# Placing a small network's matmuls singly between the matmuls of a large product

**Trace summary.** One profiled execution on the slowest core, in us unless ns is written; L12 is line 12 of the kernel. 1 busy time (PEld: TensorE's weight loads), 2 busy tenths in 40 slices (PEclk: granted clock), 3 DMA queues, 4 the chain that ended last, 5 costly groups with the idle time before them and its releaser, 6 DMA issues.

```text
span 411.6 us, 5178 instructions
## 1 busy us (share of the span) xinstructions
PE 404.5 (98%) x1781; PEld 331.9 (81%) x1781; DVE 257.7 (63%) x411; ACT 200.7 (49%) x243; POOL 15.0 (4%) x24
## 2 busy tenths in 40 slices
PE   8999999999999999999999999999999999999994
PEld 6888888888888888888888888888888888888883
DVE  4988776368562876619665396644866368663364
ACT  5875654455444544445543455435654355344121
POOL 1005300000000000000000000000000000000000
PEclk9999999999999999999999999999999999999999
DMA  7997675348443584425844277441964339541000
GB/s 275 401 401 305 210 266 193 104 138 300 166 152 105 167 297 152 153 102 181 286 135 152 87 219 265 153 153 51 307 199 142 141 100 301 187 153 51 2 26 25
DMA packets 23033, 74.12 MB, mean 180 GB/s; under 512 B 2608, under 2 KB 4016, under 8 KB 23024
## 3 DMA queue, kind: packets, MB, share of 16 engines
q1 hardware_dynamic: 21888, 71.65, 51.1%
q0 software_dynamic: 560, 1.84, 1.3%
q10 hardware_dynamic: 576, 0.52, 0.4%
HBM read 71.90 MB, written 2.10 MB: 180 GB/s over the span
## 4 chain that ended last, share of the span: by engine, by line
PE 96%; DMA 1%; DVE 1%; ACTq 0%; ACT 0%; issue 0%; DVEq 0%
PE acc L310 28%; PE acc L311 27%; PE acc L312 27%; PE mlp L338 3%; PE mlp L336 3%; PE mlp L337 2%; DMA x_in<-x 1%; PE merged L338 1%; PE merged L336 1%; PE merged L337 1%; PE turned L351 1%; PE acc L323 1%; PE acc L326 1%; PE acc L330 1%; PE spare L365 0%; ACTq L204 0%
## 5 line engine op out<-in xcount | busy, mean ns | idle before, releaser
L310 PE MATMUL acc<-a_hi,x_hi 128*128 128x512 f32 x496 | 194.1, 391 | 0.0
L311 PE MATMUL acc<-a_hi,x_lo 128*128 128x512 f32 x496 | 193.6, 390 | 0.0
L312 PE MATMUL acc<-a_lo,x_hi 128*128 128x512 f32 x496 | 193.1, 389 | 0.0
L576 DVE TENSOR_TENSOR a_lo<-a_in,a_hi 128x1024 fp32r<-128x1024 f32 x124 | 151.8, 1236 | 58.8 <-ACT a_hi L458 57.3
L458 ACT CAST a_hi<-a_in 128x1024 fp32r<-128x1024 f32 x124 | 127.7, 1047 | 32.6 <-DMA a_in<-adj_t 27.8
L312 PEld LDWEIGHTS acc<-a_lo,x_hi 128*128 128x128 f32 x496 | 93.1, 188 | 20.0
L310 PEld LDWEIGHTS acc<-a_hi,x_hi 128*128 128x128 f32 x496 | 93.1, 188 | 19.8
L311 PEld LDWEIGHTS acc<-a_hi,x_lo 128*128 128x128 f32 x496 | 93.1, 188 | 19.7
L478 ACT ACTIVATE h<-mlp,params_sb 128x512 f32<-128x512 f32 x44 | 30.2, 687 | 87.7 <-PE mlp L338 87.7
L581 DVE CAST h_hi<-h 128x512 fp32r<-128x512 f32 x59 | 25.1, 426 | 60.5 <-ACT h L478 53.5
L585 DVE TENSOR_TENSOR h_lo<-h,h_hi 128x512 fp32r<-128x512 f32 x59 | 40.8, 692 | 2.0
(11 more groups left out here) (76 smaller groups left out, 169.1 us busy)
## 6 DMA issues: line engine op xcount, KB each, us to landing
a_in<-adj_t SPq DMA_DIRECT2D x124, 512.0 KB, 3.9
a_in<-adj_t SPq DMA_DIRECT2D x8, 256.0 KB, 5.6
out<-normed POOLq DMA_DIRECT2D x7, 256.0 KB, 3.5
x_sb<-x SPq DMA_DIRECT2D x6, 256.0 KB, 6.2
x_in<-x SPq DMA_DIRECT2D x6, 256.0 KB, 5.8
w_in<-wts SPq DMA_DIRECT2D x1, 512.0 KB, 7.5
x_sb<-x ACTq DMA_DIRECT2D x2, 128.0 KB, 4.6
x_in<-x ACTq DMA_DIRECT2D x2, 128.0 KB, 5.0
```

What stands on the lines that cost most here:

```text
L310: nc.tensor.matmul(acc[b][:, :], xh, ah, start=(t == 0), stop=False)
L311: nc.tensor.matmul(acc[b][:, :], xl, ah, start=False, stop=False)
L312: last = nc.tensor.matmul(acc[b][:, :], xh, al, start=False, stop=(t == T - 1))
L576: nc.vector.tensor_tensor(a_lo[:, s, :], a_in[:, g % LOADS, :], a_hi[:, s, :].bitcast(F32), ALU.subtract).then_inc(a_lo_ready, 1)
```

**Old kernel.**

| what | value |
|---|---|
| median of 3 runs | 413.61 us (413.04 to 414.23) |
| the profiled execution's own time | 413.28 us |
| its span in the trace | 411.6 us |
| TensorE matmul, busy | 404.5 us (98%) |
| VectorE, busy | 257.7 us (63%) |
| ScalarE, busy | 200.7 us (49%) |
| granted TensorE clock, mean | 0.998 of full speed |

**Computes.**

```python
def _cxin_conv(x, a, eps, W, b):
    ax = a @ x                          # a: 4096 x 4096, x: 4096 x 128
    h = ax + (1.0 + eps[0]) * ax
    for i in range(3):
        h = jax.nn.relu(h @ W[i].T + b[i])
    return h
out1 = _cxin_conv(x1, adj, eps1, W1, b1)
out2 = _cxin_conv(x2, adj, eps2, W2, b2)
merged = jnp.concatenate((out1, out2), axis=1)
return layernorm(x1 + merged @ Wm.T + bm)
```

**Patch.** Each layer's three matmuls stand one by one: the first behind the first tile of the first branch's group, the second behind its second tile, the third behind the first tile of the second branch's group, so that where the second branch runs three accumulation matmuls lie between any two. The wait for h is divided: the first matmul waits for h_hi, the third for h_lo. The first half of the merge is spread over step 9 and the second over step 10. The transposes move from the end of step 11 to step 12, at the third place.

```diff
-            def accumulate(b, c, g):
+            def accumulate(b, c, g, behind_slot=lambda u: None):
...
                     last = nc.tensor.matmul(acc[b][:, :], xh, al, start=False, stop=(t == T - 1))
+                    if u < GSLOTS - 1:
+                        behind_slot(u)
                 return last
...
+            def spread(bank, k, b, m, n, part, start, stop):
+
+                if part == 0:
+                    pe.wait_ge(h_hi_ready[b], count(m, STAGES, n))
+                    return nc.tensor.matmul(bank[:, :], w_hi[:, k, :], h_hi[:, b, :], start=start, stop=False)
+                if part == 1:
+                    return nc.tensor.matmul(bank[:, :], w_lo[:, k, :], h_hi[:, b, :], start=False, stop=False)
+                pe.wait_ge(h_lo_ready[b], count(m, STAGES, n))
+                return nc.tensor.matmul(bank[:, :], w_hi[:, k, :], h_lo[:, b, :], start=False, stop=stop)
...
-            def mlp_step(m, s):
+            def mlp_part(m, s, part):
 
                 if 2 <= s < 2 + 2 * LAYERS:
-                    layer((s - 2) % 2, m, (s - 2) // 2)
-                if s == 9:
-                    merge(0, m)
-                    merge(1, m)
-                if s == 11:
+                    b, l = (s - 2) % 2, (s - 2) // 2
+                    done = spread(mlp[b], b * LAYERS + l, b, m, l, part, True, True)
+                    if part == 2:
+                        done.then_inc(layer_done[b], 1)
+                if s in (9, 10):
+                    b = s - 9
+                    done = spread(merged, 2 * LAYERS + b, b, m, LAYERS, part, b == 0, b == 1)
+                    if (b, part) == (1, 2):
+                        done.then_inc(merge_done, 1)
+                if s == 12 and part == 2:
                     turn(m)
...
-                    last = accumulate(0, c, s)
+                    def first_part(u):
+                        if m is not None:
+                            mlp_part(m, s, 0)
+
+                    def last_part(u):
+                        if m is not None:
+                            mlp_part(m, s, 2)
+
+                    last = accumulate(0, c, s, first_part)
                     if s == GROUPS - 1:
                         last.then_inc(acc1_done, 1)
+                    if m is not None:
+                        mlp_part(m, s, 1)
+                    if behind > s - lags[s]:
+                        last_part(0)
                     while behind <= s - lags[s]:
-                        accumulate(1, c, behind).then_inc(group_used, 1)
+                        accumulate(1, c, behind, last_part).then_inc(group_used, 1)
                         behind += 1
-                    if m is not None:
-                        mlp_step(m, s)
```

**Predicted.** The prediction took TensorE to bound the kernel where the change acts. The 413.6 us before, plus 7.8 us for six waits and 0 for the matmuls' pace, gave 421.4 us, range 417.5 to 424.5.

**After the run.** New time over old: 1.0169, so slower.

The changed kernel took 420.54 us (median of 5 runs, 420.46 to 421.03) against 413.61 us before, a median of 5 runs as well: ratio 1.0169, 95% interval 1.0158 to 1.018. It is slower by 1.7%. The span in the trace grew from 411.6 to 418.9 us, at the same instruction count; the mean granted clock is 0.997 of full speed (0.998 before), and TensorE's busy share fell only from 98% to 97%.

What follows compares the result with a forecast made beforehand.

Steps and rivals of the forecast that it cites:

- The direction and the place: Before TensorE's step 14: VectorE's chain, shifted 2.05 us against 0.84 us slack, makes TensorE wait in six passes; slower, chance 0.89.
- The size of the wait: At TensorE's step 14: about 1.2 us standing, 1.3 with semaphore and refilling, six times in the loop, 7.8 us.
- The pace of the spread matmuls: At six layers and one merge per pass: spreading saves at most 2.0 us in seven passes or loses as much; entered 0.
- The time by which step 12's a_lo is early: At step 12, after ScalarE's copy 13, held back by the later merge: a_lo still ready some 0.3 us before it is asked for.
- The other side: At step 14 and the spread matmuls: VectorE's shifted chain still fits and the slow pace goes altogether, ending at 411.6 us.

**Why the prediction was right, and which terms were off.**

The main cause of the loss is the move of the four transposes from the end of step 11 to a place nine matmuls into step 12. VectorE takes its work in order, and the residual add that waits for the transposes stands ahead of the last two a_lo subtractions (the low parts of the adjacency's tiles), which TensorE needs at step 14. With that move alone in the kernel before, the time was 422.09 us; with everything of the change but that move, the transposes in step 11, it was 412.61 us; before it was 413.61 us and with the whole change 420.54 us.

**The direction and the place** were forecast from two timelines of the kernel before: the last a_lo ended 0.84 us ahead of the matmul that asks for it, the transposes move by about 2.05 us, so the chain ends 1.21 us too late, at step 14, in six passes. After, it ended 244.16 - 242.96 = 1.20 us late, six times. That step held to a hundredth. It held because nothing in VectorE's row changed its length (4.34 us from the residual's start to the last a_lo's end before, 4.35 after), only its beginning.

**The size of the wait** was put at 1.3 us, a tenth of it for the semaphore and refilling, for which no row was given; it cost 1.40. From the start of one matmul to the next it takes 1.49 us instead of 0.227, which is 1.26, and the matmul behind the wait holds the next one back to 0.34 us instead of 0.227, another 0.11; the few after that are slower by some hundredths in all. With only the transposes moved, a pass is 1.39 to 1.40 us longer, and six passes make 8.4 of the 8.5 us that this kernel lost. The prediction's 7.8 us was low by 0.6.

**The pace of the spread matmuls** was entered as 0, between a gain of at most 2.0 us and a loss as large. It is a gain: a pass with the spread matmuls and the transposes in step 11 is 49.62 us against 49.74, 0.12 us in each of seven passes, 0.84 us; the whole kernel's times, with the kernel before run again beside it, give 413.58 - 412.61 = 0.97 us. This is the term that missed by most: the change's own aim was reached, at less than half of its bound. The two errors have opposite signs: with both put right the forecast of 421.4 us becomes 421.2. The measured 420.54 us is 0.6 us lower still, and this lies outside the loop's passes. In the traces the first chunk, whose work the change leaves as it was, was 0.29 us shorter after than before (by the start of the first layer matmul, its earlier place allowed for), and the traced execution before, at 413.28 us, was itself 0.33 us below its median. Over all six kernels' traces the length of that chunk varies by 1.05 us, so no step of the prediction answers for these 0.6 us.

**The time by which step 12's a_lo is early**, 0.3 us by the prediction's count, was right: after, it ends at 235.49 + 1.23 = 236.72 in the trace, and step 12 starts nine matmuls ahead of the transposes, at 237.03. The later merge costs nothing there.

**The other side**, that the shifted chain still fits and the slow pace goes altogether (411.6 us), did not come: the chain did not fit. Nor does the slow pace go altogether: the kernel with the transposes put back took 412.61 us.

That it is VectorE's order, and not the transposes' place as such, is shown by the kernel whose TensorE program is that of the change, with the transposes late, and where only two of VectorE's subtractions stand earlier: 412.94 us and no wait. The Trainium skill, page "TensorE: Matmul & The Clock Gate", section "Architectural detail: the array is 16× 32×32, not 1× 128×128", says that ScalarE and VectorE are strict first-in, first-out queues. By that rule VectorE would stand at the residual even with the next subtraction ready. The trace agrees: after, VectorE stood 3.10 us ahead of the residual, from 236.7 to 239.8, while ScalarE, in three casts in a row from 234.41, 2.93 us in all, had ended all three by 237.34:

```profile
234.41 2.93 ACT L480 CAST a_hi<-a_in 128x1024 fp32r<-128x1024 f32 x3
```

The last two of these casts are what the two subtractions behind the residual read. With the first of the two moved into that gap, and the second ahead of the variances, the wait vanished.

What stays open is why matmuls follow each other at 0.231 us for nine starts from the first of a layer's three on, when these stand in a row, and a little faster when they stand singly. No run here takes that apart; only the gain of 0.12 us a pass is measured.

**What to carry to other kernels.**

Moving work to a later place on the busiest engine cost next to nothing there (0.02 us a pass), but it also moves whatever waits for it on an engine that works in order, and everything behind that. Before such a move, measure from the consumer's start to the last result behind it that the busiest engine needs, and compare with the matmul that asks for it; if the shift is larger than the slack, the rest is paid in every pass; here a shift of 2.05 us against a slack of 0.84 us cost 1.40 us in each of six passes. The cure here was the order on the waiting engine: what is already ready and soon needed was put ahead of what must wait.

**What the runs showed of the hardware that was not expected.**

A wait costs more than its idle time. The profile puts 1.10 us of idle time ahead of step 14's first matmul, but with only the transposes moved a pass got 1.40 us longer: the shown end of the matmul before hides 0.16 us (its modelled length is 0.39, the next start would come after 0.227), and the restart costs the rest. The weight load (PEld) stood as well: in the stretch of the wait after the change

```profile
242.73:244.22 1.49, 0.39 (x2) 0.00 (x1) 1.49 (x7) 0.97 (x2) 0.00 (x0) 1.00 0.26 44
```

the third number, PEld's busy time, is 0.00. The next matmul's weights were not loaded while TensorE stood, though they depend on x alone: in the program the wait for a_lo stands ahead of the load as well as of the matmul, and the trace puts 1.5 us of waiting for the a_lo on the load. The granted clock, the third number from the end, stayed at 1.00 across this wait, and behind all twelve waits of 1.10 us: six in the changed kernel and six in the one where only the transposes moved.

With the transposes three matmuls later still, and waits of 1.78 us instead of 1.10, it did not always stay: in the traced execution the granted clock fell to 0.50 behind two of six such waits, for eight matmuls or 3.4 us each, which made those passes 1.61 us longer. So one more delay of 0.68 us in each of six passes cost 4.1 us by itself and in that execution 3.2 us more by the clock. Why it fell behind these two waits and not behind the other four stays open.
